# More, smaller SiLU visits on ScalarE, and an output product moved three steps earlier, in a fused FFN, selective scan, FFN kernel

## The chip, the cores and the metric

One core of one Trainium2 chip runs the whole program. The metric is the device time in microseconds (us), the median of 3 runs. Engines: PE is TensorE's matmul, PEld its weight load, DVE is VectorE, ACT is ScalarE, POOL is GpSimd, SP is SyncE.

## The reference

The input is 4 sequences of 2048 tokens with 512 channels, all float32. Three layers follow each other, each with a layer norm ahead of it and a residual: an FFN, a selective-scan mixer, the FFN again.

```python
x = x + 0.5 * ffn(layernorm(x), ...)
x = x + mixer(layernorm(x), ...)
x = x + 0.5 * ffn(layernorm(x), ...)
# mixer (D_INNER = 1024, D_STATE = 16, D_CONV = 4)
xz = (inp - mean(inp)) @ W_in;  x, z = split(xz)
u = silu(conv4(x) + conv_b)                     # depthwise over time
Bm, Cm = split(u @ W_x);  delta = softplus(u @ W_dt + b_dt)
h[t] = exp(delta[t] * A) * h[t-1] + delta[t] * Bm[t] * u[t];  y[t] = sum_s h[t] * Cm[t]
out = ((y + u * D) * silu(z)) @ W_out + residual
```

## The kernel before

`program` runs `ffn_phase`, `mixer_phase`, `ffn_phase`. The change is in `mixer_phase` alone.

The mixer works in 32 chunks of T = 256 tokens (8 per sequence). Channels lie on the partitions: 8 channel blocks b of 128. The 16 states are in 4 groups of SG = 4. A chunk has NU = 32 steps, and step n belongs to block b = n // 4 and state group g = n % 4. In a step, ScalarE writes exp(delta * A) for four states into two PSUM banks (two `ACTIVATE` of 128x256 each, L1193), VectorE runs four scans of 256 tokens on them (L1276) and multiplies the first two states by C (L1289), GpSimd makes delta * u * B for two steps at once (L977) and multiplies the other two states by C (L995), and TensorE turns the products by transposes that add into PSUM (L1426). There are three PSUM banks for the exponentials (`NA = 3`), so ScalarE can write a pair only when the scans of the pair three before it, and the product with C where that pair stays in PSUM, are done. In steps 4, 5, 20 and 21 (`ALL_IN_PSUM`) all four states stay in PSUM and VectorE makes the second product with C as well (L1298), just after the next step's first scan, in place of GpSimd.

All else is hung onto these steps by lists of step numbers, the `_AT` lists. A number counts from the first step of the chunk whose data the work belongs to, so -11 is step 21 of the chunk before, and 42 is step 10 of the chunk after. Each engine goes through its own program in order, and semaphores join them. On TensorE the order inside a step is: output products, B and C product, delta product (`DT_AT`), gate product (`GATE_AT`), input product (`IN_AT`), transposes of steps n-4 and n-3, `turn_back`. The input products stand in steps 3, 7, 11, ... and are followed one step later by ScalarE's `first_tap` (L1037), which stands between the two pairs of exponentials of steps 0, 4, 8, ...; then VectorE adds three more taps (L1254). ScalarE's `relu` (L1100, L1101) stands between the pairs in steps 2, 6, 10, ... `gated` on VectorE (L1262, `YG_AT = 4 b + 10`) ends a block's y; the one of block 7 comes at the end of step 6 of the next chunk.

SiLU needs another function table than Exp and Ln. ScalarE therefore visits it in batches at the end of two steps of each chunk, 5 and 21: table load (L1223), SiLU of four blocks of z (L1066, 128x1024), SiLU of four blocks of u (L1043, 128x1024), table load back (L1228).

The output product sums 8 blocks for each of two halves j of a chunk's 256 tokens into one bank, in four parts of two blocks (`OUT_AT`; the first four numbers are j = 0). The last part of j = 0 needs `gated` of block 7 (`s_g`). Then ScalarE copies it out (`EVAC_AT`, L1080) and puts the next residual in (`RES_AT`, L1075).

Of the kernel before, what the change touches and what calls it, by code (L numbers as in the profile page):

```python
# [17 lines left out]
ACT = mybir.ActivationFunctionType  # L18
# [6 lines left out]
ND = DI // P  # L25
# [13 lines left out]
NG = DS // SG  # L39
NU = NG * ND  # L40
# [648 lines left out]
def mixer_phase(nc, hT_pad, xs_in, ahead, w_dt, w_out, w_k, mu_r, mu_k, bc_dram, out):  # L689
# [8 lines left out]
    with ExitStack() as ctx:  # L698
        def sb(n, shape):
            return ctx.enter_context(nc.sbuf_tensor(f"mx_{n}", shape, F32))  # L700

        def sem(n):
            return ctx.enter_context(nc.semaphore(f"mx_{n}"))
# [8 lines left out]
        u = sb("u", [P, 2, ND, T])  # L712
# [4 lines left out]
        gy = sb("gy", [P, 2, ND, T])  # L717
# [27 lines left out]
        s_cq = sem("conv_ready")  # L745
        s_u = sem("u_ready")
# [22 lines left out]
        s_zc = sem("z_copied")  # L769
        s_zs = sem("z_silu")  # L770
# [14 lines left out]
        GATE_AT = [NG * b - 11 for b in range(ND)]  # L785
        BC_AT, CLEAR = [-10], -1
        DU_AT = [NG * b - 2 for b in range(ND)]
        SB = ND // 2
        DT_AT = [NG * b - 8 for b in range(ND)]
        U_SILU_AT = [SB * NG * k - NU + 5 for k in range(ND // SB)]  # L790
        Z_SILU_AT = [SB * NG * k + 5 for k in range(ND // SB)]
        YT_AT = [NG * b + NG + 5 for b in range(ND)]
        BACK_AT = [NG * b + NG + 5 for b in range(ND)]
        YG_AT = [NG * b + NG + 6 for b in range(ND)]
        OUT_AT = [NU - 6, NU - 2, NU + 2, NU + 10, NU + 13, NU + 14, NU + 15, NU + 18]
        OUT_PARTS = len(OUT_AT) // TJ
        LAST_OUT_AT = [24, 26]
        RES_AT = [NU - 7, NU + 12]
        EVAC_AT = [NU + 12, NU + 20]
        TAPS, ZCOPY, COPY = 1, 1, 2  # L800
        RELU, EXP, LOG, ADD = 2, 2, 3, 5
        KEEP_LAG, SUMC_LAG, SUM_LAG = 1, 3, 4
# [30 lines left out]
        def due(units, n, i, lag=0):  # L833

            shifts = [s for s in (2, 1, 0, -1) if not isinstance(i, int) or 0 <= i + s <= LAST]
            return [(b, s) for s in shifts for b, at in enumerate(units) if at + lag == n - NU * s]

        def due_before(units, n, lag=0):

            return [(b, c) for c in (1, 0) for b, at in enumerate(units) if at + lag + NU * c == n]  # L840
# [5 lines left out]
        def y_sum(b):  # L846
            return ps_y[b % 2][:, 0:T]
# [181 lines left out]
        def _(act):  # L1029
            A = nc.scalar  # L1030
# [7 lines left out]
                             scale=cw[:, 0, b:b + 1]).then_inc(s_c0, 1)  # L1038

            def silu_u(c, cp, k):  # L1040
                q = u[:, cp, SB * k:SB * (k + 1), :]
                act.wait_ge(s_cq, ND * c + SB * (k + 1))
                A.activation(q, q, ACT.Silu).then_inc(s_u, SB)  # L1043

            def copy_y(c, b):

# [2 lines left out]

            def skip(c, cp, b):  # L1050

                act.wait_ge(s_u, ND * (c + 1))
                act.wait_ge(s_yt, ND * c + (b + 1))
                A.activation(y_sum(b), u[:, cp, b, :], ACT.Copy, scale=d_sb[:, b:b + 1]).then_inc(s_yd, 1)

# [5 lines left out]
                A.activation(gy[:, cp, b, :], m_bank(b)[:, 0:T], ACT.Copy).then_inc(s_zc, 1)  # L1061

            def silu_z(c, cp, k):
                q = gy[:, cp, SB * k:SB * (k + 1), :]
                act.wait_ge(s_zc, ND * c + SB * (k + 1))
                A.activation(q, q, ACT.Silu).then_inc(s_zs, SB)  # L1066

            def residual(c, j):

# [7 lines left out]
            def copy_out(c, j):  # L1077

                act.wait_ge(s_po, TJ * c + (j + 1))
                A.activation(xo[:, j, :], ps_c[:, :], ACT.Copy).then_inc(s_o, 1)  # L1080
# [8 lines left out]
            def copy_bc(c):  # L1089
                act.wait_ge(s_pb, c + 1)  # L1090
                if not is0(c):
                    act.wait_ge(s_bcd, 16 * c)
                A.activation(bc[:, :], ps_c[0:2 * DS, 0:T], ACT.Copy).then_inc(s_bc, 16)
# [13 lines left out]
            def log(c, b):  # L1107
                act.wait_ge(s_en, ND * c + (b + 1))
                A.activation(en[:, b % 2, :], en[:, b % 2, :], ACT.Ln, bias=1.0).then_inc(s_sp, 1)
# [34 lines left out]
            def prologue():  # L1144
                act.wait_ge(s_wv, 16 * 6)
                A.preload_act_table_set("silu_and_others")
                for n in range(EARLIEST, 0):
# [20 lines left out]
                    for b, c in due_before(DT_AT, n, LOG):  # L1168
                        if b > 0:
                            log(c, b)  # L1170
                    if due_before(Z_SILU_AT, n):
                        A.preload_act_table_set("silu_and_others")
                    for k, c in due_before(U_SILU_AT, n):
                        silu_u(c, c, k)
                    for k, c in due_before(Z_SILU_AT, n):
                        silu_z(c, c, k)
                    if due_before(Z_SILU_AT, n):
                        A.preload_act_table_set("natural_log_exp_and_others")

            def body(i, par, first):  # L1180
                for n in range(NU):
# [3 lines left out]
                    for half in range(2):  # L1185
                        p = 2 * n + half
                        if in_psum(before(p)):
                            keep_psum(i, p)
                        else:
                            bank_scanned(i, p)  # L1190
                        for k in range(SD):
                            s = SG * g + SD * half + k
                            ins = A.activation(ps_da[DA_BANK[p]][:, k, :], dl[:, b % NL, :], ACT.Exp, scale=a_sb[:, b, s:s + 1])  # L1193
                        ins.then_inc(s_da, 1)
                        if half == 0:
                            for bb, s in due(DT_AT, n, i, RELU):
                                relu(i + s, bb)
                            for bb, s in due(IN_AT, n, i, TAPS):
                                first_tap(i + s, (par + s) % 2, bb)
                            for bb, s in due(YT_AT, n, i):  # L1200
                                copy_y(i + s, bb)
                                skip(i + s, (par + s) % 2, bb)
# [8 lines left out]
                    for bb, s in due(BC_AT, n, i, COPY):  # L1211
                        copy_bc(i + s)
                    for j, s in due(EVAC_AT, n, i):
                        copy_out(i + s, j)
                    for j, s in due(RES_AT, n, i):
                        if not (isinstance(i, int) and i + s == LAST):
# [3 lines left out]
                    for bb, s in due(DT_AT, n, i, LOG):  # L1220
                        log(i + s, bb)
                    if due(Z_SILU_AT, n, i):
                        A.preload_act_table_set("silu_and_others")  # L1223
                        for k, s in due(Z_SILU_AT, n, i):
                            silu_z(i + s, (par + s) % 2, k)
                        for k, s in due(U_SILU_AT, n, i):
                            silu_u(i + s, (par + s) % 2, k)
                        A.preload_act_table_set("natural_log_exp_and_others")  # L1228

            def epilogue():  # L1230
                for n in range(NU):
                    if n < KEEP_LAG:
                        keep(LAST, NU + n - KEEP_LAG)
                    for b in due_after(YT_AT, n):
                        copy_y(LAST, b)
                        skip(LAST, LAST % 2, b)
# [116 lines left out]
        def _(pe):  # L1353
# [57 lines left out]
            def last_out_product(j, bs):  # L1411

                if bs[0] == 0:
                    pe.wait_ge(s_rl, ND * (LAST + 1))
                pe.wait_ge(s_g, ND * LAST + (bs[-1] + 1))
                for b in bs:
                    ins = M.matmul(ps_m[j][:, :], gy[:, LAST % 2, b, j * P:(j + 1) * P], w_out_sb[:, b, :],
                                   start=(b == 0), stop=(b == ND - 1), skip_group_check=True)
                if bs[-1] == ND - 1:
                    ins.then_inc(s_po, 1)  # L1420
# [55 lines left out]
            def body(i, par, first):  # L1476
                for n in range(NU):
                    if isinstance(i, int) and i == LAST and n in LAST_OUT_AT:
                        k = LAST_OUT_AT.index(n)
                        for j in range(TJ):  # L1480
                            last_out_product(j, range(2 * k, 2 * k + 2))
                    for part, s in due(OUT_AT, n, i):
                        if isinstance(i, int) and i + s == LAST:
# [86 lines left out]
def program(nc, inp, w_in, conv_w, conv_b, w_x, w_dt, b_dt, w_out, a_mat, d_vec, w_r, w_k, w_v, mu_r, mu_k, out):  # L1570
    xs = nc.dram_tensor("xs_scratch", (BATCH, SEQ, DM), F32).ap()
    x2 = nc.dram_tensor("x2_scratch", (BATCH, SEQ, DM), F32).ap()
    hT_pad = nc.dram_tensor("hT_scratch", (P, NB, BATCH * ROW), F32).ap()
    bc_dram = nc.dram_tensor("bc_scratch", (2 * DS, T), F32).ap()
    with ExitStack() as ctx:
        ahead = Ahead(nc, ctx, w_in, conv_w, conv_b, w_x, b_dt, d_vec, a_mat)
        ffn_phase(nc, "f1", inp, w_r, w_k, w_v, mu_r, mu_k, xs, ahead, hT_pad)
        mixer_phase(nc, hT_pad, xs, ahead, w_dt, w_out, w_k, mu_r, mu_k, bc_dram, x2)
        ffn_phase(nc, "f2", x2, w_r, w_k, w_v, mu_r, mu_k, out, ahead)
# [22 lines left out]
```

## Time and profile before

| | |
|---|---|
| median of 3 runs | 5177.06 us (5176.44 to 5180.01) |
| profiled execution | 5180.01 us |
| its span, first to last instruction | 5178.2 us |
| PE busy | 4693.1 us (91%) |
| DVE busy | 4584.5 us (89%) |
| POOL busy | 3878.2 us (75%) |
| ACT busy | 3753.9 us (72%) |
| mean granted clock of TensorE | 0.972 |

The shares are means over three phases. The mixer's chunks run from about 700 to 4510 us of the span, 32 chunks of about 120 us, and this is where the change lies. A timeline row is: start, duration, engine, line, operation, and in brackets the idle time of the engine ahead of it with what ended it. "x2" merges two instructions that follow each other.

### The profile page before, as it was taken

How to read it: one execution, taken by the hardware profiler on the slowest of the kernel's cores; microseconds unless marked ns; L12 is line 12 of the kernel's file. 1: busy time of each engine (PE TensorE's matmuls, PEld its weight loads, DVE VectorE, ACT ScalarE, POOL GpSimd, SP SyncE). 2: the span in 40 equal slices, each digit the busy share in tenths (PEclk: the TensorE clock that was granted, in tenths of full speed). 3: DMA queues.
4: the chain of work that ended last, by engine and by line, in shares of the span. 5: the costliest groups of instructions: out<-in, count | busy, mean ns of one | idle time of the engine just before them, and what ended most of it. 6: DMA issues, size and time to landing. Idle time of an engine off the chain costs nothing. (4 is left out here: it accounts for less than half of the span.)

```text
span 5178.2 us, 79404 instructions
## 1 busy us (share of the span) xinstructions
PE 4693.1 (91%) x23936; PEld 3776.5 (73%) x23936; DVE 4584.5 (89%) x7668; ACT 3753.9 (72%) x9592; POOL 3878.2 (75%) x1637
## 2 busy tenths in 40 slices
PE   8999988898888988898899888888988989789999
PEld 6778767777777777777777777777777777668887
DVE  6777669999999999999999999999999999977775
ACT  5656557888787888888788887878888788744443
POOL 1111059999999999999999999999999999931110
PEclk9999999999999999999999999999999999989999
DMA  3222231111111111111111111111111111111111
GB/s 84 89 83 75 109 106 43 52 46 46 54 58 54 50 46 46 46 46 46 50 55 46 46 54 56 56 50 46 46 46 46 46 46 47 65 61 49 66 57 41
DMA packets 137375, 291.88 MB, mean 56 GB/s; under 512 B 23280, under 2 KB 40688, under 8 KB 136944
## 3 DMA queue, kind: packets, MB, share of 16 engines
q1 hardware_dynamic: 136944, 286.75, 16.4%
q8 instruction: 195, 3.19, 0.2%
q14 instruction: 236, 1.93, 0.1%
HBM read 218.53 MB, written 68.18 MB: 55 GB/s over the span
## 5 line engine op out<-in xcount | busy, mean ns | idle before, releaser
L977 POOL TENSOR_TENSOR mx_dbu<-mx_bs,mx_du 128x2048 f32<-128x2048 f32 (+1 forms) x513 | 2327.2, 4537 | 120.9 <-DVE mx_hp L1276 120.6
L1193 ACT ACTIVATE mx_ps_da<-mx_dl,mx_a 128x256 f32<-128x256 f32 x4096 | 1776.3, 465 | 99.0 <-DVE mx_hp L1276 61.6
L1276 DVE TENSOR_TENSOR_SCAN mx_ps_da<-mx_ps_da,mx_hst,mx_dbu 128x256 f32<-128x256 f32 x2016 | 1405.5, 737 | 125.1 <-ACT mx_ps_da L1193 106.9
L1276 DVE TENSOR_TENSOR_SCAN mx_hp<-mx_ps_da,mx_hst,mx_dbu 128x256 f32<-128x256 f32 x1568 | 1145.6, 731 | 11.5 <-ACT mx_ps_da L1193 11.5
L995 POOL TENSOR_TENSOR mx_hp<-mx_hp,mx_cs 128x1024 f32<-128x1024 f32 (+1 forms) x512 | 1069.4, 2095 | 1.3 <-ACT mx_hst L1117 1.3
L1396 PE MATMUL mx_ps_m<-mx_u,mx_w_dt 128*128 128x256 f32 x4096 | 930.8, 381 | 2.7 <-issue 2.7
L1396 PEld LDWEIGHTS mx_ps_m<-mx_u,mx_w_dt 128*128 128x128 f32 x4096 | 762.9, 191 | 95.7 <-issue 3.3
L1378 PE MATMUL mx_ps_m<-mx_hT,mx_w_in 128*128 128x256 f32 x2048 | 554.0, 417 | 279.7 <-DVE mx_u L1254 279.4
L1289 DVE TENSOR_TENSOR mx_hc<-mx_ps_da,mx_cs 128x512 f32<-128x512 f32 x1024 | 683.5, 667 | 2.8 <-issue 1.9
L1378 PEld LDWEIGHTS mx_ps_m<-mx_hT,mx_w_in 128*128 128x128 f32 x2048 | 395.9, 203 | 389.8 <-DVE mx_u L1254 330.5
L1426 PEld LDWEIGHTS mx_ps_y<-mx_ident,mx_hp 128*128 128x128 f32 x3584 | 444.5, 143 | 321.5 <-POOL mx_hp L995 174.8
L1426 PE MATMUL mx_ps_y<-mx_ident,mx_hp 128*128 128x128 f32 x3584 | 555.7, 279 | 117.7 <-POOL mx_hp L995 117.7
L1426 PE MATMUL mx_ps_y<-mx_ident,mx_hc 128*128 128x128 f32 x4096 | 636.4, 279 | 16.3 <-DVE mx_gy L1262 16.3
L247 POOL TENSOR_TENSOR f_rstd<-f_ve,f_half 128x4 f32<-128x4 f32 x48 | 48.4, 1008 | 681.6 <-DVE f_ve L414 681.6
L1137 ACT ACTIVATE mx_hst<-mx_ps_da 128x2 f32<-128x2 f32 x1022 | 172.5, 169 | 505.8 <-DVE mx_hc L1289 503.0
L1367 PE MATMUL mx_ps_m<-mx_hT,mx_w_in 128*128 128x259 f32 x2048 | 515.2, 396 | 5.2 <-PEq L60 3.2
L1426 PEld LDWEIGHTS mx_ps_y<-mx_ident,mx_hc 128*128 128x128 f32 x4096 | 496.8, 145 | 20.8 <-DVE mx_gy L1262 14.7
L1406 PE MATMUL mx_ps_c<-mx_w_out,mx_gy 128*128 128x512 f32 x992 | 467.2, 593 | 0.0
L1367 PEld LDWEIGHTS mx_ps_m<-mx_hT,mx_w_in 128*128 128x128 f32 x2048 | 391.0, 200 | 73.3 <-issue 17.7
L1254 DVE SCALAR_TENSOR_TENSOR mx_u<-mx_ps_m,mx_cw,mx_u 128x256 f32<-128x256 f32 x768 | 355.4, 463 | 30.1 <-ACT mx_u L1037 29.4
L253 POOL TENSOR_TENSOR mx_w_in<-f_xhT 128x2048 f32<-128x2048 f32 x30 | 111.1, 3703 | 324.8 <-ACT f_xhT L303 324.8
L1406 PEld LDWEIGHTS mx_ps_c<-mx_w_out,mx_gy 128*128 128x128 f32 x992 | 170.3, 192 | 118.4 <-issue 118.4
(126 smaller groups left out, 7440.4 us busy)
## 6 DMA issues: line engine op xcount, KB each, us to landing
mx_bs<-bc_scratch SPq DMA_DIRECT2D x128, 512.0 KB, 4.3
mx_cs<-bc_scratch SPq DMA_DIRECT2D x128, 512.0 KB, 3.7
mx_hT<-hT_scratch SPq DMA_DIRECT2D x32, 518.0 KB, 4.1
hT_scratch<-f_h2T SPq DMA_DIRECT2D x16, 1024.0 KB, 8.9
mx_xo<-xs_scratch SPq DMA_DIRECT2D x32, 512.0 KB, 3.7
x_scratch<-mx_xo SPq DMA_DIRECT2D x32, 512.0 KB, 2.9
f_x<-in_L_attn_inp SPq DMA_DIRECT2D x12, 1024.0 KB, 6.5
xs_scratch<-f_x SPq DMA_DIRECT2D x12, 1024.0 KB, 4.3
```

Source lines behind the costliest of these rows:

```text
L977: G.tensor_tensor(dbu[:, n % NM:n % NM + k].rearrange("p n s t -> p (n s) t"), bs[:, g:g + k].rearrange("p n s t -> p (n s) t"), bcast(du[ ...
L995: G.tensor_tensor(h, h, cs[:, g:g + k, SD:SG, :], ALU.mult).then_inc(s_pr, k - 1 + step_to(n))
L1137: A.activation(hst[:, b, SG * g:SG * g + SD], ps_da[DA_BANK[p]][:, :, T - 1], ACT.Copy).then_inc(s_kd, 1)
L1193: ins = A.activation(ps_da[DA_BANK[p]][:, k, :], dl[:, b % NL, :], ACT.Exp, scale=a_sb[:, b, s:s + 1])
L1254: V.scalar_tensor_tensor(out=q, in0=in_bank(b)[:, step:step + T], scalar=cw[:, step, b:b + 1], in1=q, op0=ALU.mult, op1=ALU.add).then_inc( ...
L1276: ins = V.tensor_tensor_scan(da if in_psum(p) else hp[:, n % NH, k, :], da, dbu[:, n % NM, s, :], 0.0 if first else hst[:, b, SG * g + s:S ...
L1289: V.tensor_tensor(hc[:, n % NC, :, :], ps_da[DA_BANK[2 * n]][:, :, :], cs[:, g, 0:SD, :], ALU.mult).then_inc(s_m2, 1)
L1367: ins = M.matmul(in_bank(b)[:, 0:TH], w_in_sb[:, f, b * P:(b + 1) * P], hT[cp][:, f, :], start=(f == 0), stop=(f == NB - 1))
L1378: ins = M.matmul(m_bank(b)[:, 0:T], w_in_sb[:, f, DI + b * P:DI + (b + 1) * P], hT[cp][:, f, PAD_L:PAD_L + T], start=(f == 0), stop=(f == ...
L1396: ins = M.matmul(m_bank(b)[:, 0:T], w_dt_sb[:, k, b * P:(b + 1) * P], u[:, cp, k, :], start=(k == 0), stop=(k == ND - 1))
L1406: ins = M.matmul(ps_c[:, :], gy[:, cp, b, j * P:(j + 1) * P], w_out_sb[:, b, :], start=False, stop=(b == ND - 1), skip_group_check=True)
L1426: ins = M.matmul(y_sum(b)[:, j * P:(j + 1) * P], pair[:, k, j * P:(j + 1) * P], ident[:, :], is_transpose=True, start=(first and k == 0 an ...
```

## The change

The SiLU visits go from two per chunk over four blocks each to four per chunk over two blocks each, at steps 29, 5, 13 and 21. In `skip`, the wait is for the two blocks that it needs. The last part of the j = 0 output product moves from 42 to 39 (step 10 to step 7 of the next chunk), with it the copy out and the next residual from 44 to 41 (step 12 to step 9), and the first part of j = 1 from 45 to 43 (step 13 to step 11).

```diff
-        SB = ND // 2
-        U_SILU_AT = [SB * NG * k - NU + 5 for k in range(ND // SB)]
-        Z_SILU_AT = [SB * NG * k + 5 for k in range(ND // SB)]
+        U_SILU_AT = [2 * NG * k - NU - 3 for k in range(ND // 2)]
+        Z_SILU_AT = [2 * NG * k - 3 for k in range(ND // 2)]
...
-        OUT_AT = [NU - 6, NU - 2, NU + 2, NU + 10, NU + 13, NU + 14, NU + 15, NU + 18]
+        OUT_AT = [NU - 6, NU - 2, NU + 2, NU + 7, NU + 11, NU + 14, NU + 15, NU + 18]
-        RES_AT = [NU - 7, NU + 12]
-        EVAC_AT = [NU + 12, NU + 20]
+        RES_AT = [NU - 7, NU + 9]
+        EVAC_AT = [NU + 9, NU + 20]
...
             def silu_u(c, cp, k):
-                q = u[:, cp, SB * k:SB * (k + 1), :]
-                act.wait_ge(s_cq, ND * c + SB * (k + 1))
-                A.activation(q, q, ACT.Silu).then_inc(s_u, SB)
+                q = u[:, cp, 2 * k:2 * k + 2, :]
+                act.wait_ge(s_cq, ND * c + (2 * k + 2))
+                A.activation(q, q, ACT.Silu).then_inc(s_u, 2)
...
             def skip(c, cp, b):
-                act.wait_ge(s_u, ND * (c + 1))
+                act.wait_ge(s_u, ND * c + 2 * (b // 2) + 2)
...
             def silu_z(c, cp, k):
-                q = gy[:, cp, SB * k:SB * (k + 1), :]
-                act.wait_ge(s_zc, ND * c + SB * (k + 1))
-                A.activation(q, q, ACT.Silu).then_inc(s_zs, SB)
+                q = gy[:, cp, 2 * k:2 * k + 2, :]
+                act.wait_ge(s_zc, ND * c + (2 * k + 2))
+                A.activation(q, q, ACT.Silu).then_inc(s_zs, 2)
```

## Rows read from the trace of the kernel before

**Rows 1.** Windows view, 1000 us of the mixer: length, busy us (instructions), clock.

```profile
2000.00:3000.00 1000.00, 899.96 (x4796) 726.60 (x4796) 959.08 (x1631) 808.32 (x2249) 960.98 (x400) 0.97 0.15 50
```

**Rows 2.** Waits view: who waited for whom, us in total, times, longest.

```profile
DVE mx_ps_da L1276 <- ACT mx_ps_da L1193: 131.2, 71, 5.1
...
POOL mx_dbu L977 <- DVE mx_hp L1276: 120.6, 65, 2.2
...
DVE mx_ps_da L1276 <- POOL mx_dbu L977: 18.5, 26, 2.2
...
DVE mx_hp L1276 <- ACT mx_ps_da L1193: 12.8, 12, 1.3
```

**Rows 3.** Instruction groups by shape on ACT: busy us, mean ns, idle before.

```profile
L1223 ACT ACT_TABLE_LOAD x64 | 82.1, 1283 | 1.1
...
L327 ACT ACTIVATE f_ka_hi<-f_ka 128x512 fp32r<-128x512 f32 x128 | 81.0, 633 | 4.0
...
L1066 ACT ACTIVATE mx_gy<-mx_gy 128x1024 f32<-128x1024 f32 x64 | 67.8, 1059 | 0.7
L1043 ACT ACTIVATE mx_u<-mx_u 128x1024 f32<-128x1024 f32 x64 | 66.8, 1043 | 3.0 <-DVE mx_u L1254 3.0
```

**Rows 4.** Timeline of ACT in one chunk: switch after step 5, step 22, steps 29 and 30.

```profile
2535.36 1.28 ACT L1223 ACT_TABLE_LOAD   x1
...
2539.97 0.17 ACT L1141 ACTIVATE mx_hst<-mx_ps_da 128x2 f32<-128x2 f32 x1
...
2601.49 0.87 ACT L1193 ACTIVATE mx_ps_da<-mx_dl,mx_a 128x256 f32<-128x256 f32 x2
...
2603.22 0.88 ACT L1193 ACTIVATE mx_ps_da<-mx_dl,mx_a 128x256 f32<-128x256 f32 x2
...
2627.07 0.87 ACT L1193 ACTIVATE mx_ps_da<-mx_dl,mx_a 128x256 f32<-128x256 f32 x2
...
2628.02 0.86 ACT L1193 ACTIVATE mx_ps_da<-mx_dl,mx_a 128x256 f32<-128x256 f32 x2
```

**Rows 5.** Timeline of DVE, same chunk: steps 6, 8, 22, 30.

```profile
2541.08 0.76 DVE L1276 TENSOR_TENSOR_SCAN mx_ps_da<-mx_ps_da,mx_hst,mx_dbu 128x256 f32<-128x256 f32 x1 [1.63 <-ACT mx_ps_da L1193]
...
2544.87 0.40 DVE L1262 TENSOR_TENSOR mx_gy<-mx_ps_y,mx_gy 128x256 f32<-128x256 f32 x1
...
2549.65 0.73 DVE L1276 TENSOR_TENSOR_SCAN mx_hp<-mx_ps_da,mx_hst,mx_dbu 128x256 f32<-128x256 f32 x1
...
2602.40 0.76 DVE L1276 TENSOR_TENSOR_SCAN mx_ps_da<-mx_ps_da,mx_hst,mx_dbu 128x256 f32<-128x256 f32 x1 [1.94 <-ACT mx_ps_da L1193]
...
2631.36 1.36 DVE L1276 TENSOR_TENSOR_SCAN mx_ps_da<-mx_ps_da,mx_hst,mx_dbu 128x256 f32<-128x256 f32 x2
```

**Rows 6.** Timeline of PE, same chunk: its step 7, then step 15.

```profile
2542.23 1.92 PE L1367 MATMUL mx_ps_m<-mx_hT,mx_w_in 128*128 128x259 f32 x8
...
2545.41 0.65 PE L1426 MATMUL mx_ps_y<-mx_ident,mx_hc 128*128 128x128 f32 x4 [0.82 <-DVE mx_gy L1262]
...
2574.11 1.88 PE L1406 MATMUL mx_ps_c<-mx_w_out,mx_gy 128*128 128x512 f32 x4
2575.83 1.92 PE L1367 MATMUL mx_ps_m<-mx_hT,mx_w_in 128*128 128x259 f32 x8
```

**Rows 7.** Timeline of ACT and DVE in step 16 of that chunk.

```profile
2577.79 0.56 ACT L1037 ACTIVATE mx_u<-mx_ps_m,mx_cb,mx_cw 128x256 f32<-128x256 f32 x1 [2.85 <-PE mx_ps_m L1367]
...
2578.45 0.88 ACT L1193 ACTIVATE mx_ps_da<-mx_dl,mx_a 128x256 f32<-128x256 f32 x2
...
2579.36 0.75 DVE L1276 TENSOR_TENSOR_SCAN mx_hp<-mx_ps_da,mx_hst,mx_dbu 128x256 f32<-128x256 f32 x1 [1.29 <-ACT mx_ps_da L1193]
```

**Rows 8.** Another chunk's step 7 on PE, and the windows view there.

```profile
1818.98 0.66 PE L1426 MATMUL mx_ps_y<-mx_ident,mx_hp 128*128 128x128 f32 x4 [2.42 <-POOL mx_hp L995]
...
1819.91 3.60 PE L1367 MATMUL mx_ps_m<-mx_hT,mx_w_in 128*128 128x259 f32 x8
...
1820.00:1823.30 3.30, 3.30 (x9) 2.45 (x8) 3.30 (x7) 3.24 (x12) 3.30 (x1) 0.50 0.00 0
```

## The prediction

> **What bounds the kernel now.** I read the mixer's windows first, since the page's shares mix three phases. In 1000 us of the mixer [rows 1] VectorE is busy for 959, GpSimd for 961, ScalarE for 808, TensorE's matmuls for 900. VectorE and GpSimd are close together, so the waits have to say which one sets the pace [rows 2]. GpSimd stands 120.6 us on VectorE's scans, VectorE only 18.5 us on GpSimd. What VectorE waits for is ScalarE's exponentials: 131.2 + 12.8 = 144.0 us. So VectorE bounds, with some 5 us of waiting in a chunk of 120, and GpSimd's 4% is slack that VectorE's waits make. A microsecond more of waiting on VectorE is a microsecond more of time; ScalarE's 19% idle is worth nothing except where it keeps ScalarE ahead.
>
> Where are these waits? Two in each chunk follow the SiLU visits: 1.63 us at step 6 and 1.94 at step 22 of the chunk shown [rows 5]. 32 such chunks give 114 of the 144 us. A visit there keeps ScalarE from its exponentials from 2535.36 to 2539.97, that is 4.61 us [rows 4], and three PSUM banks let it be only so far ahead. Some 30 us are left for other places, of which step 16 is one: there ScalarE waits 2.85 us for an input product, and VectorE then 1.29 for ScalarE [rows 7].
>
> **The change, part by part.**
>
> *Shorter visits at 5 and 21.* The two SiLU take 1059 and 1043 ns at 1024 elements [rows 3]. No row has a SiLU of 512; the nearest is a float32 activation of 128x512 between SBUF tiles, 633 ns [rows 3]. Bounds: 530 (half of 1059, no fixed part) and 633. I take 633, since the fixed part is paid per instruction. A visit gets 0.43 + 0.41 = 0.84 us shorter, 3.77 in place of 4.61. Both waits behind it are longer than that, so they shrink in full: 64 x 0.84 = -54 us. Bounds -54 and -65.
>
> *New visits at 13 and 29.* 31 at step 29, 32 at step 13 (the one before the first chunk lies in the start, where a few us at most show; I give it 0). Each costs 3.77 us of ScalarE and two table loads of 1283 ns that did not exist. What covers it is read from step 29 [rows 4, 5]. ScalarE ends step 29 and could begin the load where the exponentials of step 30 now begin, at 2628.02. They then begin at 2631.79 and end 0.86 later, at 2632.65. VectorE wants them at 2631.36: a wait of 1.3 us. Then `relu` stands between the pairs (steps 14 and 30 are of the kind 4k+2), as in step 22, where the second pair ends 1.74 us after the first (2604.10 against 2602.36) [rows 4]. At step 22 VectorE fills this with a second product with C, as steps 20 and 21 keep all states in PSUM; steps 13 and 29 don't. It has only two scans, 1.36 us [rows 5], so it waits about 0.4 more. Together 1.7 us a visit, 63 x 1.7 = +107. Bounds: 1.2 (SiLU at 530 ns, ScalarE somewhat further ahead) and 2.1 (step 13 with less lead than step 29): +76 to +132.
>
> At step 13 there is one reservation: before, step 12 carried the copy out and the residual, which would have taken ScalarE's lead away; the change moves them to step 9. There ScalarE waits for VectorE anyway, since the banks hold it back, so I cost that move at nothing; without this cover it is 1.2 us a chunk.
>
> The Trainium skill (ScalarE: Activation LUTs, What ACT_TABLE_LOAD costs) gives about 2.66 us for a switch to another set, the load of 1283 ns and a drain of about 1380. The trace agrees with the load and shows no such drain: the instruction after the load begins at once. With the skill's figure, 126 more switches would add roughly 170 us to the sum, an estimate from that page.
>
> *The output part at 39.* On TensorE it stands ahead of step 7's input product and needs `gated` of block 7, which VectorE ends at step 6: 2544.87 + 0.40 = 2545.27 [rows 5]. TensorE now begins that input product at 2542.23 [rows 6], three microseconds before. So the part waits, and the input product is queued behind it, and behind that the transposes and step 8's delta product. TensorE restarts 0.14 us after `gated` (2545.41 [rows 6]). An output part takes 1.72 (2574.11 to 2575.83), the input product 1.92 [rows 6]: ready at 2549.05. ScalarE's `first_tap` for step 8 is held till then, and the second pair with it. In step 16 these begin 0.66 us after `first_tap` begins and take 0.88 [rows 7]: 2550.59. VectorE wants them at 2549.65 [rows 5]. A wait of about 0.97 us, 31 times: +30.
>
> That is with TensorE's clock at 2.4 GHz. Before the part TensorE would stand still for some 3 us. After a pause of 2.42 us in another chunk the clock was at 1.2 GHz (0.50) and the input product took 3.60 in place of 1.92 [rows 8]. So it may cost 1.7 more, in no chunk or in all: 0 to +52. Rows show both levels after pauses like this, I take half: +26. The Trainium skill (TensorE: Matmul & The Clock Gate, Part 4: PE-mode transpose) says that transposes do not count as work for the clock; since transposes are most of what lies ahead of this point, that page alone would put the price at its upper end.
>
> *What gets better elsewhere.* Step 16's input product is late because output parts at 10, 13, 14 and 15 queue ahead of it; after the change there are three from step 9 on, so it comes 1.7 us earlier against VectorE, plus what VectorE waits at 14. And VectorE's 18.5 us on GpSimd should go, since GpSimd gets more slack. Of the 30 + 18.5 us I take 25 as saved. Bounds 0 and -40.
>
> *Nothing:* the weaker wait in `skip` (its SiLU is done long before); the part at 43 (the residual it needs is in at step 9); EVAC and RES at 41; SP's queue, where no issue moves.
>
> *Sum:* -54 + 107 + 30 + 26 - 25 = +84 us on the profiled execution's 5180.0, so 5264. That execution is 2.9 above the median of the three runs, 5177.06, so 5261. Slower by 1.6%.
>
> **The rivals.**
>
> 1. *The new visits are hidden, and it ends faster.* If ScalarE is 1.7 us further ahead at steps 13 and 29, because the banks are free sooner than I read, they cost nothing: -54 + 30 + 26 - 25 = -23, 5154. It decides from below 0.36 us a visit (23 / 63). For it: ScalarE is idle 19% of the mixer. Against: that idle time is waiting for banks, it can't be stored, and a 4.61 us visit already shows waits of 1.63 and 1.94 where cover is best.
>
> 2. *The output part is hidden.* TensorE arrives late at step 7 for another reason, or ScalarE takes the delay up: -54 + 107 - 25 = +28, 5205. For it: TensorE waits for `gated` at step 7 already (0.82 us [rows 6]). Against: that wait is behind the input product, not ahead of it.
>
> 3. *The clock is low after every such pause*, and the delayed gate product delays step 12 too: 26 more than the sum, some 10 for step 12: about 5297.
>
> 4. *All cancels* (visits at 1.2, SiLU at 530 ns, output part hidden, better elsewhere in full): -65 + 76 - 40 = -29, up to no change, about 5148 to 5177. It needs every bound at once.
>
> **How the numbers follow.** Chances: the sum with its terms near the values taken, 5225 to 5290, 0.70, 5261 being its middle; rival 2 0.11; rival 3 0.10; rival 1 0.05; rival 4 0.04. The range of 8 in 10 takes in the forecast, rival 2's upper half and rival 3's lower: 5212 to 5300. A measurement of this kernel can tell about 0.2%, 10 us, from no change. Faster by more: rival 1 and a part of 4, 0.06. Within 0.2%: 0.03. Slower: 0.91.
>
> **What the profile after would show.** 128 table loads of each kind in place of 64; SiLU of 128x512 near 633 ns; a visit of 3.8 us. VectorE's waits for exponentials: near 0.8 at step 6 and 1.1 at step 22, new ones of about 1.7 in two pieces at steps 14 and 30, about 1 to 2.7 at step 8, none at 16, in total near 240 us against 144. GpSimd's wait for scans grows by about as much as VectorE's. TensorE stands before the output part in step 7, released by `gated`. The prediction is wrong if the visits at 13 and 29 show no wait (then rival 1), if the output part shows no wait ahead of it (rival 2), or if VectorE's waits grow while the time does not.

## The result

The changed kernel takes 5294.85 us (median of 4 runs, 5293.89 to 5295.66) against 5176.75 before (5175.91 to 5180.01): a ratio of 1.0227, 95% interval 1.0209 to 1.0245. It is 118 us slower. The forecast was 84 us slower, 5261, with a range of 5212 to 5300. Between the two profiled executions the difference is 114 us (5294.01 and 5180.01).

Where the 118 us are is read from what VectorE waits for, as before [rows 2]. The waits of the changed kernel (engine and what it wanted, from whom, us in total, times, longest; every line number behind the deleted one is one lower):

```profile
POOL mx_dbu L976 <- DVE mx_hp L1275: 217.8, 123, 3.9
...
DVE mx_ps_da L1275 <- ACT mx_ps_da L1192: 162.7, 129, 5.3
...
DVE mx_hp L1275 <- ACT mx_ps_da L1192: 114.7, 93, 4.0
...
PE mx_ps_c L1405 <- DVE mx_gy L1261: 93.4, 31, 3.5
```

VectorE's waits for exponentials went from 144.0 to 277.4 us, +133. Its 18.5 us on GpSimd are gone. 133 - 18.5 = 115 us, against 114 between the profiled executions. GpSimd's wait for scans grew by 97 us, slack and no cost. The fourth row is new: 31 times TensorE stands ahead of the output part and waits for `gated`.

In 1000 us of the mixer VectorE is busy for 927 where it was 959 [rows 1]; the second row is for later, TensorE's stretch around the output part (length, busy us of PE, PEld, DVE, ACT, POOL, then the clock):

```profile
2000.00:3000.00 1000.00, 879.51 (x4629) 701.94 (x4628) 926.92 (x1572) 828.06 (x2232) 930.13 (x387) 0.96 0.15 48
...
2596.10:2602.80 6.70, 5.24 (x8) 2.86 (x9) 5.88 (x10) 2.71 (x9) 4.05 (x3) 0.50 0.00 0
```

VectorE's idle times in the same chunk as in [rows 5] now stand at steps 6, 8, 14 (two), 22 and 30 (two):

```profile
2593.32 0.76 DVE L1275 TENSOR_TENSOR_SCAN mx_ps_da<-mx_ps_da,mx_hst,mx_dbu 128x256 f32<-128x256 f32 x1 [0.78 <-ACT mx_ps_da L1192]
2605.52 0.75 DVE L1275 TENSOR_TENSOR_SCAN mx_hp<-mx_ps_da,mx_hst,mx_dbu 128x256 f32<-128x256 f32 x1 [3.54 <-ACT mx_ps_da L1192]
2627.38 1.40 DVE L1275 TENSOR_TENSOR_SCAN mx_ps_da<-mx_ps_da,mx_hst,mx_dbu 128x256 f32<-128x256 f32 x2 [1.37 <-ACT mx_ps_da L1192]
2629.11 0.75 DVE L1275 TENSOR_TENSOR_SCAN mx_hp<-mx_ps_da,mx_hst,mx_dbu 128x256 f32<-128x256 f32 x1 [0.33 <-ACT mx_ps_da L1192]
2657.95 0.76 DVE L1275 TENSOR_TENSOR_SCAN mx_ps_da<-mx_ps_da,mx_hst,mx_dbu 128x256 f32<-128x256 f32 x1 [1.08 <-ACT mx_ps_da L1192]
2688.35 1.40 DVE L1275 TENSOR_TENSOR_SCAN mx_ps_da<-mx_ps_da,mx_hst,mx_dbu 128x256 f32<-128x256 f32 x2 [1.36 <-ACT mx_ps_da L1192]
2690.08 0.75 DVE L1275 TENSOR_TENSOR_SCAN mx_hp<-mx_ps_da,mx_hst,mx_dbu 128x256 f32<-128x256 f32 x1 [0.33 <-ACT mx_ps_da L1192]
```

VectorE's idle time, summed by the step it stands in and averaged over 27 chunks of each trace (chunks 3 to 29 counted from 0), us a chunk:

| step | 6 | 8 | 14 | 16 | 22 | 30 | 0 | others | sum |
|---|---|---|---|---|---|---|---|---|---|
| before | 1.71 | 0 | 0 | 0.53 | 2.01 | 0 | 0.60 | 0.2 | 5.0 |
| after | 0.85 | 3.16 | 1.73 | 0 | 1.16 | 1.73 | 0.06 | 0 | 8.7 |

3.7 us a chunk more, times 32, is 118 us. One wait is larger than forecast by more than a few tenths: step 8, 3.16 us on average and 2.3 to 4.0 from chunk to chunk. What lies behind it on TensorE, where [rows 6] had the input product at 2542.23, 1.15 us into step 6:

```profile
2597.56 3.78 PE L1405 MATMUL mx_ps_c<-mx_w_out,mx_gy 128*128 128x512 f32 x4 [3.44 <-DVE mx_gy L1261]
2601.14 2.78 PE L1366 MATMUL mx_ps_m<-mx_hT,mx_w_in 128*128 128x259 f32 x8
2603.76 0.60 PE L1425 MATMUL mx_ps_y<-mx_ident,mx_hp 128*128 128x128 f32 x4
```

The output part takes 3.58 us from its start to that of the product behind it, where [rows 6] has 1.72, and the input product lasts 2.78 in place of 1.92. The window row above says why: TensorE had 1.2 GHz (0.50) from 2596.10 to 2602.80, over the whole part and most of the product. Over the first 2 us of the pause (2594.12 to 2596.10) the clock was still 0.99; it fell while TensorE stood still, and ahead of the pause TensorE had done nothing but transposes since 2590.6. ScalarE then stands 5.11 us ahead of `first_tap`, and VectorE 3.54 behind it.

The visits themselves, instruction groups on ScalarE (busy us, mean ns). There are 127 in the chunks, 63 more than before; the one ahead of the first chunk loads its tables on other lines:

```profile
L1222 ACT ACT_TABLE_LOAD x127 | 162.9, 1283 | 2.2
...
L1065 ACT ACTIVATE mx_gy<-mx_gy 128x512 f32<-128x512 f32 x128 | 80.7, 630 | 1.4
L1042 ACT ACTIVATE mx_u<-mx_u 128x512 f32<-128x512 f32 x128 | 78.8, 615 | 6.7 <-DVE mx_u L1253 6.7
```

### The profile page after: what moved, and what is told of

Same layout as the page of the kernel before. It is cut to its first block and busy times, and to the rows that moved or that the text cites. A ratio compares the mean times of both kernels' runs of the same rounds, so it can differ in the third digit from the quotient of the medians.

```text
span 5292.2 us, 79790 instructions
## 1 busy us (share of the span) xinstructions
PE 4723.0 (89%) x23936; PEld 3774.3 (71%) x23936; DVE 4592.8 (87%) x7668; ACT 3937.5 (74%) x9848; POOL 3879.9 (73%) x1637
## 5 line engine op out<-in xcount | busy, mean ns | idle before, releaser
L1377 PE MATMUL mx_ps_m<-mx_hT,mx_w_in 128*128 128x256 f32 x2048 | 541.9, 410 | 309.0 <-DVE mx_u L1253 309.0
L1405 PE MATMUL mx_ps_c<-mx_w_out,mx_gy 128*128 128x512 f32 x992 | 523.6, 654 | 93.4 <-DVE mx_gy L1261 93.4
L1405 PEld LDWEIGHTS mx_ps_c<-mx_w_out,mx_gy 128*128 128x128 f32 x992 | 185.6, 209 | 237.3 <-issue 135.9
```

The lines of the kernel that those rows point to most:

```text
L1377: ins = M.matmul(m_bank(b)[:, 0:T], w_in_sb[:, f, DI + b * P:DI + (b + 1) * P], hT[cp][:, f, PAD_L:PAD_L + T], start=(f == 0), stop=(f == ...
L1405: ins = M.matmul(ps_c[:, :], gy[:, cp, b, j * P:(j + 1) * P], w_out_sb[:, b, :], start=False, stop=(b == ND - 1), skip_group_check=True)
```

## The experiments

Times are medians, each beside runs of the kernel before on the same chip; the ratio is against those.

### The visits alone

```diff
 (changed kernel)
-        OUT_AT = [NU - 6, NU - 2, NU + 2, NU + 7, NU + 11, NU + 14, NU + 15, NU + 18]
-        RES_AT = [NU - 7, NU + 9];  EVAC_AT = [NU + 9, NU + 20]
+        OUT_AT = [NU - 6, NU - 2, NU + 2, NU + 10, NU + 13, NU + 14, NU + 15, NU + 18]
+        RES_AT = [NU - 7, NU + 12];  EVAC_AT = [NU + 12, NU + 20]
```

> The four SiLU visits alone; output parts, copy out and residual stand where they stood before the change. By the sum of the prediction: the waits at steps 6 and 22 fall by 0.86 us each (-55), those at 14 and 30 come to 1.7 each (+107), at step 13 the residual of step 12 leaves 0.6 us less lead (+18), some 25 saved elsewhere: +45, about 5222 us, no new wait at step 8. Rival: the 34 us by which the whole change was slower than forecast come from the table loads or the visits; then this is +80 or more, 5257 or above.

Measured 5216.62 against 5179.51 us, ratio 1.0071 (1.0054 to 1.0088): +37, where +45 was expected. The rival falls, the visits are not what the forecast missed. Step 8 has no wait. The waits at steps 16 and 0 are gone here too (0.53 and 0.60 us before, 0 and 0.06 now), with no output part moved: the visits alone make that saving. At step 14 VectorE waits longer than after the full change (1.37 + 0.33 there):

```profile
2589.58 1.40 DVE L1275 TENSOR_TENSOR_SCAN mx_ps_da<-mx_ps_da,mx_hst,mx_dbu 128x256 f32<-128x256 f32 x2 [2.18 <-ACT mx_ps_da L1192]
2591.31 0.75 DVE L1275 TENSOR_TENSOR_SCAN mx_hp<-mx_ps_da,mx_hst,mx_dbu 128x256 f32<-128x256 f32 x1 [0.32 <-ACT mx_ps_da L1192]
```

In this chunk it is 0.80 us more; averaged over 27 chunks the wait is 2.41 against 1.73, 0.68 more. ScalarE has the copy out and the residual in step 12, one step ahead of the visit, and no idle time between them and the table load; in the changed kernel, with both in step 9, it idles 0.7 us in each of steps 12 and 13, waiting for VectorE, so its lead is whole. No run moves these two alone, as the output part ahead of them has to move too.

### The output side alone

```diff
 (kernel before)
-        OUT_AT = [NU - 6, NU - 2, NU + 2, NU + 10, NU + 13, NU + 14, NU + 15, NU + 18]
-        RES_AT = [NU - 7, NU + 12];  EVAC_AT = [NU + 12, NU + 20]
+        OUT_AT = [NU - 6, NU - 2, NU + 2, NU + 7, NU + 11, NU + 14, NU + 15, NU + 18]
+        RES_AT = [NU - 7, NU + 9];  EVAC_AT = [NU + 9, NU + 20]
```

> The output parts at 39 and 43 and the copy out and residual at 41 alone, with the two SiLU visits of before. If the miss lies in the output part and the clock behind its pause: a wait of about 3.2 us at step 8, 31 times (+98), less some 20 saved at steps 16 and 0: about +78, 5255 us. Rival, the part costs only what the prediction took (1.8 us): +56 - 20, 5213 us.

Measured 5256.29, ratio 1.0148 (1.0131 to 1.0165): +77, where +78 was expected. With the 37 of the visits that is 114 of the 118. The two do not simply add, though: both runs count the saving at step 16 (14 us), the visits alone carry some 20 us at step 14 that the full change does not have, and step 8 costs 2.73 us a chunk here against 3.16 in the full change (13 us). These nearly cancel. Among the waits of this run, the second row stood at 12.8 us in the kernel before [rows 2]:

```profile
PE mx_ps_c L1406 <- DVE mx_gy L1262: 83.8, 31, 3.2
DVE mx_hp L1276 <- ACT mx_ps_da L1193: 82.1, 33, 3.2
```

TensorE stands 31 times ahead of the part, 2.7 us each, and VectorE as often in step 8. The wait at step 8 is 2.73 us a chunk, not the 3.2 that was expected; the profiled execution (5249.64) is also the fastest of the four, 6.6 us below the median, so the agreement of 77 with 78 is partly luck. The clock is at 1.2 GHz behind this shorter pause too: the part takes 3.2 to 3.6 us in all of chunks 1 to 30. In most of these chunks it was already there when the pause began; over the 2.76 us pause of the chunk of [rows 5] it was 0.50.

### The part one step later

```diff
 (changed kernel)
-        OUT_AT = [NU - 6, NU - 2, NU + 2, NU + 7, NU + 11, NU + 14, NU + 15, NU + 18]
+        OUT_AT = [NU - 6, NU - 2, NU + 2, NU + 8, NU + 11, NU + 14, NU + 15, NU + 18]
```

> The changed kernel with the last part of j = 0 one step later, at 40: behind the input product of step 7 and behind gated of block 7. Nothing that ScalarE needs is queued behind a wait any more, so the whole wait at step 8 should go: 5295 - 98 = about 5197 us. Rival: TensorE's load ahead of step 8's delta product delays relu and the wait only moves to step 10: 5250 or above.

Measured 5196.97 (6 runs), ratio 1.0033 (1.0021 to 1.0046). One step of TensorE's order is worth 98 us. The same work now stands behind the input product instead of ahead of it. In VectorE's waits, the second row, which was 114.7 us after the change, is down to 18.4: what is left of it are the short second waits (0.3 us) behind `relu` in steps 14 and 30:

```profile
DVE mx_ps_da L1275 <- ACT mx_ps_da L1192: 165.0, 132, 5.3
...
DVE mx_hp L1275 <- ACT mx_ps_da L1192: 18.4, 63, 0.4
```

The wait did not move to step 10.

### The pause filled

```diff
 (changed kernel, TensorE, step 7 ahead of the output part; FILL = 2)
+            def filler(c, cp, b):
+                pe.wait_ge(s_rl, ND * (c - 1) + b)
+                for r in range(FILL):
+                    for f in range(NB):
+                        M.matmul(in_bank(b)[:, 0:TH], w_in_sb[:, f, b * P:(b + 1) * P], hT[cp][:, f, :],
+                                 start=(f == 0), stop=(f == NB - 1))
...
+                    if n == 7 and not is0(i):
+                        for b, s in due(IN_AT, n, i):
+                            filler(i + s, (par + s) % 2, b)
```

> The changed kernel; in step 7 TensorE computes the input product of that step twice more, into its own bank, ahead of the output part, so that it works through most of the 3.4 us pause; the real product overwrites them. If the low clock (1.2 GHz) behind the pause makes the wait at step 8 3.2 us in place of about 1.0: the part takes 1.7 us again, the wait falls to 1.0 to 1.6, 5230 to 5250 us although TensorE does more work. Rival, the clock is a bystander: 5295 us or slower.

Measured 5235.72, ratio 1.0107 (1.0092 to 1.0124): 59 us faster than the changed kernel, with 3.6 us more of matmuls in each chunk. TensorE in the same step (the filler is the group of 16):

```profile
2568.80 3.77 PE L1376 MATMUL mx_ps_m<-mx_hT,mx_w_in 128*128 128x259 f32 x16
2572.41 1.88 PE L1414 MATMUL mx_ps_c<-mx_w_out,mx_gy 128*128 128x512 f32 x4
2574.12 1.92 PE L1367 MATMUL mx_ps_m<-mx_hT,mx_w_in 128*128 128x259 f32 x8
```

VectorE in step 8:

```profile
2577.64 0.75 DVE L1276 TENSOR_TENSOR_SCAN mx_hp<-mx_ps_da,mx_hst,mx_dbu 128x256 f32<-128x256 f32 x1 [0.96 <-ACT mx_ps_da L1193]
```

The window around part and product:

```profile
2572.00:2577.00 5.00, 5.00 (x25) 3.62 (x24) 4.68 (x8) 2.43 (x8) 2.35 (x3) 1.00 0.02 3
```

The part takes 1.71 us again and the wait in step 8 is 0.96, where the changed kernel has 3.54. The clock is 2.4 GHz, in this chunk and over part and product in all of chunks 1 to 30. The part starts at nearly the same time (4.39 us into step 6, 4.24 in the changed kernel), so the 2.58 us of difference in this chunk are the clock's; the queueing is 0.96. It is 0.92 to 0.99 in 23 of these 30 chunks. In the other seven, at the starts of sequences and next to them, it is 1.7 to 2.1, as TensorE is late there and the filler ends 0.5 to 1.4 us after `gated`. The mean is 1.16 (chunks 3 to 29), so on average the clock is worth 2.0 us of the 3.16, and queueing, with the filler's overruns in it, 1.16.

### Table loads without SiLU

```diff
 (kernel before, ScalarE, end of a step)
+                    if n in (13, 29):
+                        A.preload_act_table_set("silu_and_others")
+                        A.preload_act_table_set("natural_log_exp_and_others")
```

> The kernel before with nothing but two more pairs of table loads in each chunk, at the ends of steps 13 and 29; no SiLU moves. If a load costs its row of 1283 ns and what VectorE has as cover is 3.4 us at step 29 and 0.6 less at step 13 (there the residual stands at step 12): the visit is 2.57 us, waits of 0.1 + 0.4 at step 30 and 0.7 + 0.4 at step 14, +51, less some 20 saved at steps 16 and 0: about +30, 5207 us. Rival, each load drains for about 1.4 us more (the figure of the Trainium skill, ScalarE: Activation LUTs, What ACT_TABLE_LOAD costs): some 170 more, about 5380 us.

Measured 5204.44, ratio 1.0049 (1.0034 to 1.0064): +27. ScalarE goes from load to load to exponential in 1.29 us each, here behind step 13:

```profile
2576.37 1.28 ACT L1223 ACT_TABLE_LOAD   x1
2577.66 1.28 ACT L1224 ACT_TABLE_LOAD   x1
2578.95 0.88 ACT L1193 ACTIVATE mx_ps_da<-mx_dl,mx_a 128x256 f32<-128x256 f32 x2
```

VectorE waits 0.55 + 0.33 behind it, in step 14 of this chunk:

```profile
2579.86 1.40 DVE L1279 TENSOR_TENSOR_SCAN mx_ps_da<-mx_ps_da,mx_hst,mx_dbu 128x256 f32<-128x256 f32 x2 [0.55 <-ACT mx_ps_da L1193]
2581.58 0.75 DVE L1279 TENSOR_TENSOR_SCAN mx_hp<-mx_ps_da,mx_hst,mx_dbu 128x256 f32<-128x256 f32 x1 [0.33 <-ACT mx_ps_da L1193]
```

In this kernel a load costs its row and no more. The chunk shown is one of the mild ones: on average VectorE waits 1.20 us at step 14 and 0.56 at step 30. That is also a test of the rule for the visits: with the SiLU of 128x512 between the same loads, and the same copy out and residual at step 12 (the visits alone), these waits were 2.41 and 1.73, so 1.18 us more on ScalarE made 1.21 and 1.17 more waiting.

### More cover at the new visits

```diff
 (kernel with the part at 40)
-        ALL_IN_PSUM = (4, 5, 20, 21)
+        ALL_IN_PSUM = (4, 5, 12, 13, 20, 21, 28, 29)
```

> Four visits, part at 40, and steps 12, 13, 28 and 29 keep all four states in PSUM too, so that VectorE has a second product of 0.59 us ahead of and between the pairs there, as at steps 4, 5, 20, 21. If the wait is block less cover: the waits at 14 and 30 fall from 1.73 to about 0.7 each, while VectorE's work grows by 4 x 0.59 a chunk: +0.3 us a chunk against the kernel with the part at 40 (5197), 5207 us. Rival, the wait does not depend on this cover: 1.73 stays, and 4 x 0.59 x 32 = 75 come on top, 5272 us.

Measured 5241.41, ratio 1.0122 (1.0107 to 1.0138). The time fits neither side. The waits behaved as the first theory has it: 0.85 us a chunk at steps 14 and 30 in place of 1.73 (0.78 in the chunk shown), the size of step 6:

```profile
2572.04 0.76 DVE L1275 TENSOR_TENSOR_SCAN mx_ps_da<-mx_ps_da,mx_hst,mx_dbu 128x256 f32<-128x256 f32 x1 [0.78 <-ACT mx_ps_da L1192]
2602.46 0.76 DVE L1275 TENSOR_TENSOR_SCAN mx_ps_da<-mx_ps_da,mx_hst,mx_dbu 128x256 f32<-128x256 f32 x1 [0.78 <-ACT mx_ps_da L1192]
```

But a new one stands at step 0, 0.92 us a chunk where the kernel with the part at 40 has 0.06. In the waits view:

```profile
DVE mx_hc L1288 <- DMA mx_cs<-bc_scratch: 15.3, 15, 1.7
...
DVE mx_hc L1288 <- issue: 12.8, 15, 2.0
```

The load of C for the next chunk is released by GpSimd's products of steps 28 and up (`s_pr`). With 28 and 29 in PSUM, this count moves only at step 30. That is read from the program and fits the first row; no run gives the load its earlier start back, so it stays argued. Counted together: 4 x 0.59 x 32 = +76, 2 x 0.88 x 32 = -56, +28 for step 0, 5197 + 48 = 5245.

### The better half of each

```diff
 (kernel before)
-        OUT_AT = [NU - 6, NU - 2, NU + 2, NU + 10, NU + 13, NU + 14, NU + 15, NU + 18]
-        RES_AT = [NU - 7, NU + 12];  EVAC_AT = [NU + 12, NU + 20]
+        OUT_AT = [NU - 6, NU - 2, NU + 2, NU + 8, NU + 11, NU + 14, NU + 15, NU + 18]
+        RES_AT = [NU - 7, NU + 9];  EVAC_AT = [NU + 9, NU + 20]
```

> The two SiLU visits of before, with the output parts at 40 and 43 and the copy out and residual at 41. Only the wait at step 16 should go (0.43 us a chunk, 14 us): 5160 to 5168 us, 0.2 to 0.3% faster than before. Rival: step 16 was set by something else, no change.

Measured 5165.78 (10 runs, 5163.84 to 5170.08) against 5177.03 (14 runs): ratio 0.9977 (0.9967 to 0.9986). It is the fastest of all kernels here, by 11 us. The idle time of step 16 fell from 0.53 to 0.14 us a chunk, 12 us in 32 chunks; the other waits stayed as they were (steps 6 and 22 at 1.71 and 2.01).

## Why the prediction was right, and where it was off

**VectorE sets the pace, ScalarE's lead is what counts.** Right. The growth of VectorE's waits (115 us net) is the growth of the time (114 between the profiled executions), while GpSimd's waits grew by 97 us at no cost.

**Shorter visits at 5 and 21, -54.** Right: step 6 went from 1.71 to 0.85, step 22 from 2.01 to 1.16, 0.86 and 0.85 where 0.84 was forecast. SiLU of 512 took 630 and 615 ns, where 633 was taken. (The far bound, half of 1059 and of 1043, comes to -67 and not -65.)

**New visits at 13 and 29, +107.** Right: 1.73 us each, in two pieces (1.37 + 0.33 in the chunk shown), forecast 1.3 + 0.4. That what decides is the block on ScalarE less the cover on VectorE was shown four ways: a block shorter by 0.84 us took that much from the waits at steps 6 and 22; leaving out the SiLU (1.18 us) took 1.2 from those at steps 14 and 30; the copy out and the residual one step ahead cost 0.68 a chunk (the prediction had put this at 1.2); a second product with C brought the wait down to that of step 6. The Trainium skill (ScalarE: Activation LUTs, What ACT_TABLE_LOAD costs) gives 2.66 us for a switch. This kernel does not show it: by an estimate from that figure the loads alone would have cost some 170 us more than the 27 measured.

**The output part at 39, queueing, +30.** Right: TensorE waited for `gated` 31 times, the input product and `first_tap` were held behind it. With the clock kept up the wait was 0.92 to 0.99 us in 23 of 30 chunks. (The forecast says 0.97; its own figures, 2550.59 - 2549.65, give 0.94.)

**The clock behind the pause, +26, bound +52.** This term was sized too small. The prediction said "it may cost 1.7 more, in no chunk or in all: 0 to +52" and took half. Removing the low clock gave back 59 us, more than the bound, and removing the whole wait of step 8 gave back 98 where the two terms had 56. Two things were wrong. It was not half of the chunks: in all of chunks 1 to 30 the output part ran at 1.2 GHz over all or nearly all of its length (granted clock 0.50 to 0.56, 3.2 to 3.6 us), and the input product began 7.5 to 7.8 us after step 6 did, where the rows at 2.4 GHz give 6.1. The trace of the kernel before already spoke against half: there the input product of step 7 lasted 2.5 to 3.6 us in 19 of these 30 chunks, and about 1.92 in 11. And the bound was taken from the input product alone (3.60 against 1.92), though the output part ahead of it runs in the same low stretch: 3.58 in place of 1.72, 1.86 us more, and then 0.86 on the input product, 2.7 in the chunk shown. In 9 of the 30 chunks the product was back at 1.92 us, so on average the clock cost about 2.0 us (3.16 - 1.16). A bound with both instructions in it would have been 1.7 + 1.7 = 3.4 us, +105 for the clock. Rival 3, the clock low after every pause, is what happened, but its total of 5297 is near 5294.85 by luck: it has 26 us more for the clock where about 36 were needed, 10 us for step 12, where no wait showed, and only 25 us saved elsewhere instead of 39. The Trainium skill's rule that transposes do not count for the clock (TensorE: Matmul & The Clock Gate, Part 4: PE-mode transpose) pointed at the upper end; the runs agree with that end but do not test the rule, since what was filled in were ordinary matmuls in place of a pause.

**Better elsewhere, -25.** Too small: steps 16, 0 and the rest went from 1.3 us a chunk to about 0.1, near -39. At step 16 the respread parts give 12 us of it by themselves (the last experiment). The visits alone remove the waits at steps 16 and 0 as well, with no part moved, so most of it comes with the new waits, which leave GpSimd and TensorE more time, and is no gain of the change's own.

Together: -55 (visits shortened) + 109 (new visits) + 98 (step 8) - 39 = +113, against 118 measured (114 between the profiled executions). That the forecast came within 34 us owes something to luck: step 8 was 42 us too cheap in it, and 14 of these were made up by the saving elsewhere that it had too small.

**What was costed at nothing.** The earlier copy out and residual showed no wait at steps 9 and 10. Part 43, the wait in `skip` and SP's queue did not show either.

## What to carry to other kernels

Where an engine is held by a ring of buffers, its idle time cannot be stored: a block of work costs its length less the cover at that one place, so count the fixed parts (here two table loads) once per visit before splitting a visit. In a program that an engine runs in order, ask of each moved instruction what it waits for and what stands behind it; here one step, behind the product that another engine needs instead of ahead of it, was 98 us. And where a move makes TensorE stand still, the upper bound has to price the moved instruction itself at the low clock, and then what follows it; here the moved part had it in every chunk, the product behind it in whole or in part in 21 of 30.

## What the runs showed of the hardware

Behind a pause of 3.44 us on TensorE the matmuls ran at 1.2 GHz; with 3.6 us of matmuls put into the pause they ran at 2.4 GHz (granted clock 1.00), and the kernel was 59 us faster with more work. The output part, two products of 128x512 in float32, took 1.72 us at 2.4 GHz and 3.58 at 1.2. Two table loads in a row took 1.29 us each and the next instruction began at once.
